# Earlier operand loads, a new deal of the first slice's products, row pairs ahead of a wait, and fewer fillers

## The chip, the cores and the metric

The kernel runs on one core of one Trainium2 chip. The metric is the device time of one launch in microseconds (us). Before the change it is 1243.12 us, the median of three runs (1238.39, 1243.12 and 1249.95).

## The reference

The reference is one transformer layer over 16 sequences of 512 tokens with 128 features: normalisation, attention with 16 heads of 8 features and relative position terms, a residual, a second normalisation and a gated feed-forward of 384 hidden features. Cut to what matters here:

```python
q, k, v = proj(Wq, bq), proj(Wk, bk), proj(Wv, bv)     # (16, 16 heads, 512, 8)
idx = clip(pos[None, :] - pos[:, None], -20, 20) + 20
attn1 = einsum('bhqd,bhkd->bhqk', q, k)
attn2 = einsum('bhqd,qkd->bhqk', q, rel_k[idx])
attn = softmax((attn1 + attn2) / sqrt(8), axis=-1)
w1 = einsum('bhqk,bhkd->bhqd', attn, v)
w2 = einsum('bhqk,qkd->bhqd', attn, rel_v[idx])
x = x + (w1 + w2).reshape(B, S, E) @ Wo.T + bo
x = x + (silu(n @ wg.T) * (n @ wu.T)) @ wd.T           # n: x normalised again
```

## The kernel before

The program has four stages, one after the other, and inside each every engine runs its own list of instructions, ordered by semaphores alone. The first sets constants. The second (`stage_project`) computes q, k and v of all 16 sequences and writes them to scratch in device memory, q and k as three bfloat16 parts whose sum is the float32 value. The third (`stage_attend`), where the change lies, computes the attention. The fourth (`stage_output`) does the output projection and the feed-forward.

**Units, pairs and chunks.** A *unit* is 128 queries of one sequence with all 16 heads: 64 units. Two units make a *pair*, 32 pairs, two pairs per sequence (batch). Per pair the four slices of 128 keys give 16 *chunks*, and the loop of each engine runs over the chunks in the same order. In a chunk TensorE computes two banks of scores (`b_s`, three banks in rotation), ScalarE exponentiates them into `b_p` (line 1125, one instruction per bank), and TensorE also does some work of other kinds beside them:

- the *row pair*: two matmuls (line 877, tile `b_a`, three banks) of all scores of two heads, of a unit that comes a pair later; VectorE takes the maximum of each row (line 1161). Row pair n starts when VectorE has released a bank (`a_used`);
- the *value products* (line 992, `b_pv<-b_p,vg`), probabilities times values, in four groups per slice. A group is four matmuls in the program, and each of those is two in the trace;
- the relative terms (lines 1009 and 1025) and the transposes of the guards (line 1040).

Chunks 0, 1, 8 and 9 hold the diagonal blocks, 2, 3, 6, 7, 10 and 11 blocks beside it (`BESIDE`), 4, 5 and 12 to 15 the far ones. Before it writes scores, TensorE waits until ScalarE has read the bank that is used again (`wait_bank`, semaphore `p_ready`): for the second bank of chunk c that is the first exponential of chunk c - 1. In the far chunks that wait stands ahead of the row pair, in `BESIDE` chunks the row pair stands between the two halves of the scores.

**The guards.** A row of the score operand q holds, beside q itself, the row's maximum and end terms, which keep the exponentials in range. They come by a chain: VectorE's maxima, GpSimd's split in parts, a transpose on TensorE, a copy on ScalarE (`b_mt`, line 1131), and two DMAs of 12 KB that SyncE issues (`guard_rows`, line 727, `q<-b_mt`). TensorE waits for them (`m_in`) before the first chunk of a unit. The guards of a pair's first unit leave in chunk 13 of the pair before, those of its second unit in chunk 2.

**The operand loads.** SyncE also loads the next sequence's operands from scratch, into the other of two buffers, in every first pair of a sequence but the first and last sequence (`ahead`: pairs 2, 4, ..., 28, 14 pairs). There are 12 pieces (line 231), for each half of the heads three of k and three of q, of 192, 128 and 64 KB. A piece of q repeats one part of q in three, two or one *slots* of rows, and reads it as often from scratch. Before, piece c is issued in chunk c, when the first scores of chunk c are ready, and the values (lines 236 and 237) follow in chunk 12. All these DMAs, the guards and the store of a finished pair (line 733) leave SyncE in the order of its list. The first row pair of a sequence, issued at the start of the pair after the loads, needs all 12 pieces (`kq_in`).

**The start of the stage.** TensorE issues 12 row pairs ahead (`FIRST`), each followed by four filler matmuls (`keep_busy`, line 1059) whose result nobody reads.

Of the kernel before, what the change touches and what calls it, by code (L numbers as in the profile page):

```python
# [36 lines left out]
K_LOAD = ((0, 0, 3), (3, 0, 2), (5, 0, 1))  # L37
Q_LOAD = ((0, 0, 3), (3, 1, 2), (5, 2, 1))
NLOAD = 2 * (len(K_LOAD) + len(Q_LOAD))
PARTS = 3  # L40
OPR = SLOTS * HD
HALF = 64
# [178 lines left out]

def load_score_operands(sp, k, d, batch, p, pieces=range(NLOAD)):

    jobs = [(name, hp, slot, part, n) for hp in range(HP) for name, table in (("kop", K_LOAD), ("qop", Q_LOAD))
            for slot, part, n in table]
    for name, hp, slot, part, n in [jobs[j] for j in pieces]:
        r = slice(HALF * hp + slot * HD, HALF * hp + (slot + n) * HD)
        rows = k["k"][p][r, :, :] if name == "kop" else k["q"][p][r, :, hp, :]
        parts = d[name][bass.ds(batch, 1)].rearrange("o c (d hh hp) t -> hp (o c) d hh t", hp=HP, hh=HH)[hp]
        src = parts[part:part + n].rearrange("c d hh t -> (c d) hh t") if name == "kop" else bc(parts[part], 0, n)  # L230
        sp.dma_start(rows, src).then_inc(k["kq_in"][p], 16)
# [414 lines left out]
def stage_attend(nc, m, k, d):  # L646
# [32 lines left out]
    kq_in, v_in = k["kq_in"], k["v_in"]  # L679
    NKQ = NLOAD  # L680
    NGD = 3
# [38 lines left out]
    with nc.Block() as block:  # L720
        @block.sync
        def _(sp):
            def guard_rows(unit):

                sp.wait_ge(s["mt_copied"], unit.v + 1)
                for hp in range(HP):
                    sp.dma_start(Q[unit.p][HALF * hp + GROW:HALF * hp + ROWS, :, hp, unit.i * P:(unit.i + 1) * P],
                                 MT[hp * 6 * HH:(hp + 1) * 6 * HH, :]).then_inc(s["m_in"], 16)

            def store(pair):  # L730

                sp.wait_ge(s["norm"], pair + 1)
                sp.dma_start(d["xo"][pair:pair + 1].rearrange("o p c -> (o p) c"), XN[pair % 2][:, :])\
                    .then_inc(xo_out[pair % 2], 16)

            for p in range(ORING):
                sp.wait_ge(k["stored"][p], 16 * NOUT * len(range(p, B, ORING)))
            load_score_operands(sp, k, d, 1, 1, range(9))
            guard_rows(Unit(0))
            load_score_operands(sp, k, d, 1, 1, range(9, NLOAD))  # L740
            load_values(sp, k, d, 1, 1)

            for pair in range(PAIRS):
                batch = pair // 2
                ahead = pair % 2 == 0 and 0 < batch < B - 1
                for c in range(CHUNKS):
                    if ahead and c < NLOAD:
                        sp.wait_ge(s["s_ready"], PB2 * pair + 2 * c + 1)
                        load_score_operands(sp, k, d, batch + 1, (batch + 1) % 2, [c])
                    if ahead and c == NLOAD:  # L750
                        sp.wait_ge(s["s_ready"], PB2 * pair + 2 * c + 1)
                        load_values(sp, k, d, batch + 1, (batch + 1) % 2)
                    if c == second_guard(pair):
                        guard_rows(Unit(2 * pair + 1))
                    if c == 11 and pair:
                        store(pair - 1)
                    if c == first_guard(pair) + 1 and pair < LAST:
                        guard_rows(Unit(2 * pair + 2))
                if pair == 8:
                    for p in range(2):  # L760
                        sp.wait_ge(xo_out[p], 32)
                if pair in (17, 19):
                    load_attention(sp, k, d, (pair - 17) // 2, (pair - 17) // 2)
                if pair in (21, 23):
                    load_input(sp, k, d, (pair - 21) // 2, (pair - 21) // 2)
            store(LAST)
# [99 lines left out]
        def _(pe):  # L866
# [13 lines left out]
            def row_pairs_ahead(pair, c):  # L880

                for n in pairs_beside(pair, c)[:1]:
                    row_pair(n)
# [5 lines left out]
            def wait_bank(pair, c, n):  # L889

                if freed(PB2 * pair + 2 * c + n):
                    pe.wait_ge(s["p_ready"], freed(PB2 * pair + 2 * c + n))
# [55 lines left out]
            def scores(pair, c):  # L948

                e, pos, g = CHUNK[c]  # L950
                if pos == 3:
                    wait_bank(pair, c, 1)
                    row_pairs_ahead(pair, c)
                    side_by_side([far_scores_of_both(pair, c, hp) for hp in range(HP)]).then_inc(s["s_ready"], 2)
                    return
                unit = Unit(2 * pair + e)
                if pos == 0 and g == 0:
                    pe.wait_ge(s["m_in"], 32 * (unit.v + 1))
                    pe.wait_ge(s["qd_ready"], NQD * (unit.v + 1))
                if pos == e:  # L960
                    for n in range(2):
                        wait_bank(pair, c, n)
                        if n == 0:
                            row_pairs_ahead(pair, c)
                        diagonal_scores(pair, c, unit, n)
                        relative_scores(pair, c, unit, n).then_inc(s["s_ready"], 1)
                    return
                wait_bank(pair, c, 1)
                if c not in BESIDE:
                    row_pairs_ahead(pair, c)  # L970
                    side_by_side([far_scores(pair, c, hp) for hp in range(HP)]).then_inc(s["s_ready"], 2)
                    return
                side_by_side([beside_scores(pair, c, hp, hp, True) for hp in range(HP)]).then_inc(s["half"], 1)
                row_pairs_ahead(pair, c)
                pe.wait_ge(s["half"], len(BESIDE) * pair + BESIDE.index(c) + 1)
                side_by_side([beside_scores(pair, c, hp, 1 - hp, False) for hp in range(HP)])
                relative_scores(pair, c, unit).then_inc(s["s_ready"], 2)
# [78 lines left out]
            def keep_busy(times):  # L1056

                for _ in range(times):
                    nc.tensor.matmul(PV[:, :], K[0][:, 0, 0:P], K[0][:, 0, :], start=True, stop=True)

            for n in range(FIRST):
                row_pair(n)
                keep_busy(4)
                if n == HH + 1:
                    pe.wait_ge(s["init"], 1)
                    guard_transpose(Unit(0))

            for pair in range(PAIRS):
                first, second = Unit(2 * pair), Unit(2 * pair + 1)
                for c in range(CHUNKS):  # L1070
                    scores(pair, c)
                    for n in pairs_beside(pair, c)[1:]:
                        row_pair(n)
                    if c == second_guard(pair):
                        guard_transpose(second)
                    if pair == 0 and c < 6:
                        keep_busy(3)
                    if pair and c in (2, 3):
                        value_products(pair - 1, 3, range(2 * (c - 2), 2 * (c - 1)))
                    if pair and c in (4, 5, 6):  # L1080
                        relative_value_sums(pair - 1, ((0,), (1, 2), (3,))[c - 4])
                    if c in (4, 6, 7):
                        relative_values(first, (4, 6, 7).index(c))
                    if c == first_guard(pair) and pair < LAST:
                        guard_transpose(Unit(2 * pair + 2))
                    if c in (10, 11, 12):
                        value_products(pair, 0, ((0,), (1, 2), (3,))[c - 10])
                    if c >= 12:
                        value_products(pair, 1 + (c - 12) // 2, range(2 * (c % 2), 2 * (c % 2) + 2))
                    if pair and c in (13, 14, 15):  # L1090
                        relative_values(second, c - 13)
                    if pair == 0 and c in (14, 15):
                        for part in ((0, 1), (2,))[c - 14]:
                            relative_values(second, part)
                    if pair == LAST:
                        if c == 3:
                            first_projection()
                        if c == 11:
                            first_row_transposes()
# [385 lines left out]
```

## Time and profile before

| | us |
|---|---|
| median of three runs | 1243.12 |
| lowest and highest run | 1238.39, 1249.95 |
| profiled execution, the whole launch | 1245.63 |
| its span, first to last instruction | 1243.6 |
| TensorE busy | 1182.3 (95%) |
| VectorE busy | 938.9 (75%) |
| ScalarE busy | 711.7 (57%) |
| GpSimd busy | 578.2 (46%) |

The profile is one execution. PE is TensorE's matmuls, PEld its weight loads, DVE VectorE, ACT ScalarE, POOL GpSimd, SPq the queue of DMA issues of SyncE. A busy PE is not a PE at its peak, since matmuls overlap. The attention stage runs from 121.67 us, the first row pair, to 1090 us, so a pair takes about 29 us.

### The profile page before, as it was taken

How to read it: one execution, taken by the hardware profiler on the slowest of the kernel's cores; microseconds unless marked ns; L12 is line 12 of the kernel's file. 1: busy time of each engine (PE TensorE's matmuls, PEld its weight loads, DVE VectorE, ACT ScalarE, POOL GpSimd, SP SyncE). 2: the span in 40 equal slices, each digit the busy share in tenths (PEclk: the TensorE clock that was granted, in tenths of full speed). 3: DMA queues.
4: the chain of work that ended last, by engine and by line, in shares of the span. 5: the costliest groups of instructions: out<-in, count | busy, mean ns of one | idle time of the engine just before them, and what ended most of it. 6: DMA issues, size and time to landing. Idle time of an engine off the chain costs nothing. (4 is left out here: it accounts for less than half of the span.)

```text
span 1243.6 us, 58027 instructions
## 1 busy us (share of the span) xinstructions
PE 1182.3 (95%) x25941; PEld 805.3 (65%) x25954; DVE 938.9 (75%) x1811; ACT 711.7 (57%) x1334; POOL 578.2 (46%) x1083
## 2 busy tenths in 40 slices
PE   5888999999999999999999999999999999999998
PEld 3555366666666666666666666666666666766675
DVE  7897777787787777777777787878887777266664
ACT  6876256666666566556666666666666666622222
POOL 5986655454445444544435454444454544122321
PEclk9999999999999999999999999999999999999999
DMA  5776201111112020202021211111111200022321
GB/s 170 228 226 209 65 4 30 51 42 38 50 34 61 19 68 13 70 9 71 16 65 30 59 36 52 48 40 54 34 53 31 67 14 9 9 72 86 94 77 51
DMA packets 92799, 76.37 MB, mean 61 GB/s; under 512 B 12744, under 2 KB 88328, under 8 KB 92552
## 3 DMA queue, kind: packets, MB, share of 16 engines
q1 hardware_dynamic: 92552, 72.67, 20.2%
q8 instruction: 205, 3.36, 1.2%
q14 instruction: 42, 0.34, 0.1%
HBM read 44.86 MB, written 26.21 MB: 57 GB/s over the span
## 5 line engine op out<-in xcount | busy, mean ns | idle before, releaser
L1161 DVE TENSOR_REDUCE b_mx<-b_a 128x1 f32<-128x512 f32 x1024 | 656.2, 682 | 188.0 <-PE b_a L877 187.6
L1125 ACT ACTIVATE b_p<-b_s 128x512 f32<-128x512 f32 x1024 | 569.7, 595 | 367.0 <-PE b_s L936 229.1
L823 POOL TENSOR_TENSOR qd<-q,one 48x512 bf16<-48x512 bf16 x256 | 266.2, 1040 | 252.4 <-PE b_s L936 233.2
L992 PE MATMUL b_pv<-b_p,vg 128*32 128x256 f32 x4096 | 276.9, 384 | 0.0
L936 PE MATMUL b_s<-qd,z 112*128 112x32 bf16 (+1 forms) x6016 | 248.6, 189 | 0.3
L877 PE MATMUL b_a<-k,q 48*128 48x512 bf16 x1024 | 199.7, 386 | 17.7 <-DMA q<-b_mt 9.8
L936 PEld LDWEIGHTS b_s<-qd,z 112*128 112x128 bf16 (+1 forms) x6016 | 204.2, 98 | 10.3 <-issue 0.6
L898 PE MATMUL b_s<-q,k 54*128 54x64 bf16 (+5 forms) x4096 | 186.4, 206 | 10.6 <-ACT b_p L1125 8.2
L898 PEld LDWEIGHTS b_s<-q,k 54*128 54x128 bf16 (+1 forms) x4096 | 111.6, 95 | 106.5 <-ACT b_p L1125 37.9
L992 PEld LDWEIGHTS b_pv<-b_p,vg 128*32 128x32 f32 x4096 | 116.2, 109 | 59.9 <-issue 20.4
L802 POOL TENSOR_TENSOR b_np<-b_db,one 128x16 bf16<-128x16 bf16 x192 | 39.1, 267 | 222.7 <-issue 186.5
L877 PEld LDWEIGHTS b_a<-k,q 48*128 48x128 bf16 x1024 | 50.7, 94 | 82.7 <-ACT b_p L1125 38.9
L945 PE MATMUL b_s<-q,k 118*128 118x64 bf16 x2048 | 104.1, 195 | 0.0
L945 PEld LDWEIGHTS b_s<-q,k 118*128 118x128 bf16 x2048 | 76.8, 98 | 28.4 <-issue 28.2
L1009 PEld LDWEIGHTS b_mi<-b_p,tvd 128*32 128x32 f32 x4096 | 75.6, 110 | 11.7 <-ACT b_mt L1131 0.9
L1009 PE MATMUL b_mi<-b_p,tvd 128*32 128x64 f32 x4096 | 81.5, 219 | 0.4 <-ACT b_mt L1131 0.4
L1025 PE MATMUL b_pv<-b_wm,red 128*32 128x128 f32 x2048 | 76.3, 277 | 0.0
L1364 ACT ACTIVATE c_sg<-c_pg 128x512 f32<-128x512 f32 x48 | 28.7, 597 | 62.5 <-PE c_pg L1327 62.5
L1168 DVE TENSOR_TENSOR b_wm<-b_mi,wmask 128x512 f32<-128x512 f32 x64 | 43.9, 686 | 23.2 <-PE b_mi L1009 23.2
L209 POOL TENSOR_TENSOR c_std<-c_mv,eps 128x4 f32<-128x4 f32 x15 | 3.0, 199 | 115.2 <-DVE c_mv L202 115.2
L1025 PEld LDWEIGHTS b_pv<-b_wm,red 128*32 128x32 f32 x2048 | 51.2, 109 | 6.6
L594 DVE TENSOR_REDUCE a_gr<-a_pr 128x16 f32<-128x640 f32 x64 | 51.4, 816 | 4.5 <-PE a_pr L368 3.1
(139 smaller groups left out, 1210.3 us busy)
## 6 DMA issues: line engine op xcount, KB each, us to landing
x<-in_x SPq DMA_DIRECT2D x24, 256.0 KB, 3.3
scratch_qop<-a_parts SPq DMA_DIRECT2D x16, 384.0 KB, 2.6
scratch_kop<-a_parts SPq DMA_DIRECT2D x16, 384.0 KB, 3.4
k<-scratch_kop SPq DMA_DIRECT2D x32, 192.0 KB
q<-scratch_qop SPq DMA_DIRECT2D x32, 192.0 KB
scratch_v<-a_vr SPq DMA_DIRECT2D x16, 256.0 KB, 3.5
k<-scratch_kop SPq DMA_DIRECT2D x32, 128.0 KB
q<-scratch_qop SPq DMA_DIRECT2D x32, 128.0 KB
```

The costliest lines, as they stand in the source:

```text
L594: nc.vector.tensor_reduce(gr[:, t, :], PR[t % 2][:, :, 0:H * REL].rearrange("p c (h r) -> p h c r", h=H), AX_XY, ALU.max).then_inc(s["relm ...
L823: nc.gpsimd.tensor_tensor(dst, src, one, ALU.mult).then_inc(s["qd_ready"], 1)
L877: nc.tensor.matmul(PA[(HP * n + hp) % NBANK][:, :], Q[p][r, hh, hp, i * P:(i + 1) * P], K[p][r, hh, :], start=True, stop=True).then_inc(s[ ...
L898: ins = nc.tensor.matmul(o_, lhs, rhs, start=first, stop=True, skip_group_check=True)
L936: ins = nc.tensor.matmul(o_[keys], k["z"][0:QROWS, x0 + keys.start:x0 + keys.stop], QD[unit.v % 2][0:QROWS, heads[0]:heads[-1] + 1, b * QB ...
L945: nc.tensor.matmul(bank(pair, c, n)[:, hh * 64:(hh + 1) * 64], K[unit.p][r, hh, unit.i * P:(unit.i + 1) * P], Q[unit.p][r, hh, :, q0:q0 + ...
L992: nc.tensor.matmul(PV[V32 * a:V32 * (a + 1), g * PT:(g + 1) * PT], v[:, side, half, t, 2 * a + g, :], PR[pos][:, 4 * a + 2 * half + g, :], ...
L1009: ins = nc.tensor.matmul(MI[r0:r0 + WB * HD, grp * H * WB:(grp + 1) * H * WB], tab[:, q0 * HD:(q0 + WB) * HD], PR[place_of(unit.pair, t)][ ...
L1025: ins = nc.tensor.matmul(o_, k["red"][:, b, half, :], w, start=False, stop=True, skip_group_check=True)
L1125: nc.scalar.activation(out, src, ACT.Exp, scale=SCALE).then_inc(s["p_ready"], 1)
L1161: nc.vector.tensor_reduce(MX[unit.v % 2][:, h:h + 1], PA[(HP * n + hp) % NBANK][:, :], AX_X, ALU.max, negate=True).then_inc(s["a_used"], 1)
L1168: nc.vector.tensor_tensor(WM[:, unit.side].rearrange("p g h q -> p (g h) q"), MI[:, :].rearrange("p (n q) -> p n q", q=WB), bc(k["wmask"][ ...
```

## The change

Four edits, all in the attention stage:

1. A table `PIECES` deals the 12 operand pieces over chunks 0 to 8 (two in chunks 4, 6 and 8), and the values leave in chunk 10, not 12.
2. The first slice's value products of a pair, done in chunks 10, 11 and 12 as one, two and one group, are done as two, one and one.
3. In the far chunks the row pair stands ahead of the wait for the score bank.
4. Behind the first four row pairs of the stage stand two filler matmuls each, not four.

```diff
+PIECES = ((0,), (1,), (2,), (3,), (4, 5), (6,), (7, 8), (9,), (10, 11))
...
-                    if ahead and c < NLOAD:
+                    if ahead and c < len(PIECES):
                         sp.wait_ge(s["s_ready"], PB2 * pair + 2 * c + 1)
-                        load_score_operands(sp, k, d, batch + 1, (batch + 1) % 2, [c])
-                    if ahead and c == NLOAD:
+                        load_score_operands(sp, k, d, batch + 1, (batch + 1) % 2, PIECES[c])
+                    if ahead and c == len(PIECES) + 1:
...
                 if pos == 3:
+                    row_pairs_ahead(pair, c)
                     wait_bank(pair, c, 1)
-                    row_pairs_ahead(pair, c)
...
+                if c not in BESIDE:
+                    row_pairs_ahead(pair, c)
                 wait_bank(pair, c, 1)
                 if c not in BESIDE:
-                    row_pairs_ahead(pair, c)
...
-                keep_busy(4)
+                keep_busy(2 if n < 4 else 4)
...
-                        value_products(pair, 0, ((0,), (1, 2), (3,))[c - 10])
+                        value_products(pair, 0, ((0, 1), (2,), (3,))[c - 10])
```

SyncE's list in pair 2, from the guards of the pair's second unit to those of the next pair, before (24x8x512 is the piece with three slots, 16x8x512 with two, 8x8x512 with one):

```order
L727 DMA q<-b_mt 6x8x128 [waits b_s_mt_copied]
L727 DMA q<-b_mt 6x8x128
L231 DMA q<-scratch_qop 24x8x512 [waits b_s_s_ready]
L231 DMA q<-scratch_qop 16x8x512 [waits b_s_s_ready]
L231 DMA q<-scratch_qop 8x8x512 [waits b_s_s_ready]
...
L231 DMA q<-scratch_qop 24x8x512 [waits b_s_s_ready]
L231 DMA q<-scratch_qop 16x8x512 [waits b_s_s_ready]
L231 DMA q<-scratch_qop 8x8x512 [waits b_s_s_ready]
L733 DMA scratch_xo<-b_xn 128x256 [waits b_s_norm]
L236 DMA vr<-scratch_v 128x512 [waits b_s_s_ready]
L237 DMA vg<-scratch_guard 128x128
L727 DMA q<-b_mt 6x8x128 [waits b_s_mt_copied]
```

The same stretch in the change (its line numbers are one higher):

```order
L728 DMA q<-b_mt 6x8x128 [waits b_s_mt_copied]
L728 DMA q<-b_mt 6x8x128
L232 DMA q<-scratch_qop 24x8x512 [waits b_s_s_ready]
L232 DMA q<-scratch_qop 16x8x512 [waits b_s_s_ready]
L232 DMA q<-scratch_qop 8x8x512
...
L232 DMA q<-scratch_qop 24x8x512 [waits b_s_s_ready]
L232 DMA q<-scratch_qop 16x8x512 [waits b_s_s_ready]
L232 DMA q<-scratch_qop 8x8x512
L237 DMA vr<-scratch_v 128x512 [waits b_s_s_ready]
L238 DMA vg<-scratch_guard 128x128
L734 DMA scratch_xo<-b_xn 128x256 [waits b_s_norm]
L728 DMA q<-b_mt 6x8x128 [waits b_s_mt_copied]
```

The pieces keep their order. The third piece of each kind shares the wait of the second, the store has moved behind the values, and what the remaining waits wait for is up to three chunks earlier, which the rows do not print. The first query piece still follows the same guards and still waits for chunk 3.

TensorE's list in pair 1, chunks 10 to 12 of a pair, before (L992 is the value products, x3 and x7 the rest of one and two groups; L877 the row pair; L898 the scores; the first fence row is chunk 10's relative scores):

```order
L936 MATMUL b_s<-qd,z 32x8x2 x10
L992 MATMUL b_pv<-b_p,vg 32x256 [waits b_s_p_ready,b_s_xt_ready]
L992 MATMUL b_pv<-b_p,vg 32x256 x3
L898 MATMUL b_s<-q,k 128x64 [waits b_s_p_ready]
...
L936 MATMUL b_s<-qd,z 32x8x2 x10
L992 MATMUL b_pv<-b_p,vg 32x256 [waits b_s_p_ready,b_s_xt_ready]
L992 MATMUL b_pv<-b_p,vg 32x256 x7
L877 MATMUL b_a<-k,q 128x512 [waits b_s_a_used,b_s_p_ready]
L877 MATMUL b_a<-k,q 128x512
L898 MATMUL b_s<-q,k 128x256 x4
```

In the change:

```order
L937 MATMUL b_s<-qd,z 32x8x2 x10
L994 MATMUL b_pv<-b_p,vg 32x256 [waits b_s_p_ready,b_s_xt_ready]
L994 MATMUL b_pv<-b_p,vg 32x256 x7
L899 MATMUL b_s<-q,k 128x64 [waits b_s_p_ready]
...
L937 MATMUL b_s<-qd,z 32x8x2 x10
L994 MATMUL b_pv<-b_p,vg 32x256 [waits b_s_p_ready,b_s_xt_ready]
L994 MATMUL b_pv<-b_p,vg 32x256 x3
L878 MATMUL b_a<-k,q 128x512 [waits b_s_a_used]
L878 MATMUL b_a<-k,q 128x512
L899 MATMUL b_s<-q,k 128x256 [waits b_s_p_ready]
L899 MATMUL b_s<-q,k 128x256 x3
```

Four matmuls have moved from ahead of chunk 12's row pair to ahead of chunk 11's scores, and the wait for ScalarE (`p_ready`) has moved from the row pair to the scores behind it. The row pair keeps its wait for VectorE (`a_used`).

## Rows read from the trace of the kernel before

**Rows 1.** page, busy time of each engine
```profile
PE 1182.3 (95%) x25941; PEld 805.3 (65%) x25954; DVE 938.9 (75%) x1811; ACT 711.7 (57%) x1334; POOL 578.2 (46%) x1083
```

**Rows 2.** timeline, PE, first row pair of pairs 2, 9, 10, 15, 16, 30: start, us, instruction
```profile
204.56 0.39 PE L877 MATMUL b_a<-k,q 48*128 48x512 bf16 x2
...
410.41 0.39 PE L877 MATMUL b_a<-k,q 48*128 48x512 bf16 x2 [1.53 <-DMA q<-b_mt]
...
440.02 0.39 PE L877 MATMUL b_a<-k,q 48*128 48x512 bf16 x2
...
588.71 0.39 PE L877 MATMUL b_a<-k,q 48*128 48x512 bf16 x2 [1.40 <-DMA q<-b_mt]
...
617.59 0.39 PE L877 MATMUL b_a<-k,q 48*128 48x512 bf16 x2
...
1027.80 0.39 PE L877 MATMUL b_a<-k,q 48*128 48x512 bf16 x2
```

**Rows 3.** waits of PE from 141 to 1070 us: total us, times, longest
```profile
PE b_a L877 <- DMA q<-b_mt: 9.8, 12, 1.5
PE b_s L898 <- ACT b_p L1125: 8.0, 33, 0.4
```

**Rows 4.** timeline, SyncE's queue, pairs 13 and 14: start, us, issue
```profile
552.36 1.51 SPq L727 DMA_DIRECT2D q<-b_mt  x2
...
566.01 3.15 SPq L231 DMA_DIRECT2D q<-scratch_qop  x3
...
575.24 4.11 SPq L231 DMA_DIRECT2D q<-scratch_qop  x3
...
581.29 1.61 SPq L727 DMA_DIRECT2D q<-b_mt  x2
```

**Rows 5.** windows: stretch, length, PE, PEld, DVE, ACT, POOL, clock, DMA share, GB/s
```profile
576.00:577.00 1.00, 1.00 (x36) 0.65 (x34) 0.96 (x5) 0.65 (x2) 0.00 (x0) 1.00 0.14 47
...
579.00:579.80 0.80, 0.80 (x16) 0.21 (x6) 0.65 (x2) 0.69 (x2) 0.72 (x2) 1.00 0.19 63
...
586.00:587.00 1.00, 1.00 (x32) 0.66 (x34) 1.00 (x2) 0.98 (x2) 0.00 (x0) 1.00 0.14 45
...
752.60:753.40 0.80, 0.80 (x31) 0.55 (x26) 0.77 (x4) 0.45 (x2) 0.00 (x0) 1.00 0.09 31
```

**Rows 6.** timeline, pair 15, chunks 10 to 12: start, us, instruction, idle before
```profile
606.99 0.42 PE L992 MATMUL b_pv<-b_p,vg 128*32 128x256 f32 x3
...
607.27 0.60 ACT L1125 ACTIVATE b_p<-b_s 128x512 f32<-128x512 f32 x1 [0.35 <-PE b_s L936]
...
607.91 0.17 PEld L898 LDWEIGHTS b_s<-q,k 51*128 51x128 bf16 x8 [0.72 <-ACT b_p L1125]
...
608.67 0.42 PE L992 MATMUL b_pv<-b_p,vg 128*32 128x256 f32 x3
...
608.74 0.65 DVE L1161 TENSOR_REDUCE b_mx<-b_a 128x1 f32<-128x512 f32 x1
...
608.95 0.60 ACT L1125 ACTIVATE b_p<-b_s 128x512 f32<-128x512 f32 x1 [0.59 <-PE b_s L936]
...
609.72 0.10 PEld L877 LDWEIGHTS b_a<-k,q 48*128 48x128 bf16 x2 [0.41 <-ACT b_p L1125]
...
609.95 0.39 PE L898 MATMUL b_s<-q,k 51*128 51x256 bf16 x4
```

**Rows 7.** start of the stage: timeline of DVE, and of PE at pair 0
```profile
128.90 7.75 DVE L1161 TENSOR_REDUCE b_mx<-b_a 128x1 f32<-128x512 f32 x12 [0.58 <-PE b_a L877]
...
141.07 0.39 PE L877 MATMUL b_a<-k,q 48*128 48x512 bf16 x2 [0.71 <-DMA q<-b_mt]
```

**Rows 8.** windows: the stage's start and the start of pair 9
```profile
121.70:127.80 6.10, 6.10 (x17) 1.47 (x18) 4.32 (x7) 0.00 (x0) 5.81 (x5) 0.50 0.42 118
...
138.10:139.10 1.00, 1.00 (x6) 0.33 (x6) 0.97 (x2) 0.00 (x0) 0.92 (x2) 1.00 0.11 34
...
411.50:414.80 3.30, 3.30 (x78) 2.82 (x75) 1.91 (x4) 1.79 (x3) 0.00 (x0) 0.50 0.00 0
```

## The prediction

> **What bounds the kernel now.** I read the page's busy row first: TensorE is busy for 95% of the span, no other engine above 75% [rows 1]. So a microsecond counts where TensorE waits, or where its own work shrinks. The change takes work from it only in the fillers at the start of the stage, so its other edits can pay only out of waits.
>
> The second view is the timeline, cut into pairs by the first row pair of each [rows 2]. An undisturbed pair is 617.59 - 588.71 = 28.88 us. From pair 2 to pair 30 are 28 pairs and 1027.80 - 204.56 = 823.24 us; 28 × 28.88 = 808.64. What all disturbances cost together is therefore 14.6 us, 1.2% of the launch, and that is the most that the loads can be worth.
>
> The third view, the waits, names most of it: 9.8 us in 12 waits of the row pair that opens a pair, each released by a guard DMA (`q<-b_mt`), and 8.0 us in 33 waits of the scores for ScalarE [rows 3]. The first kind stands at the end of pairs that load operands (410.41 and 588.71 are starts of pairs behind such a one [rows 2]). The second is partly hidden, since it is counted on matmuls and many of them overlap.
>
> **Edit 1, the loads.** What holds the guards? In the SyncE queue the odd pair 13 issues its guards at 552.36, and the load pair 14 at 581.29, 28.9 us later, at the same place in the pair [rows 4]. Behind the guards of 552.36 the next pair shows no wait; behind those of 581.29 TensorE stands for 1.40 us, until 588.71 [rows 2], 7.4 us after the issue. What lies between are the six q pieces, issued at 566.01 and 575.24 [rows 4]. The windows show what they do to the DMA engines: at 576 to 577, with only the first three under way, the share is 0.14 of 16, some 2.2 engines; at 579.0 to 579.8, with the second three issued too, 0.19, some 3.0; at 586 to 587 again 0.14 [rows 5]. Six pieces thus occupy about the engines that three did: the second three do not run beside the first, they stand behind them on the same two or three engines, and the guards stand behind all. From some 2 us after 566.01 until 587 these engines are busy all the time. Total work over few engines then sets when the guards land, and issuing pieces 9 to 11 three chunks earlier only lengthens their stay in the queue. The first q piece, which opens this work, keeps its chunk. What can be gained is the time in which the queue runs dry between the sets. I found one such place, in pair 20, where the share sinks to 0.09 at 752.6 to 753.4 [rows 5]; the other load pairs stay at 0.13 or more between the sets. That is some 0.3 to 0.8 us of one pair. Bounds: 0, and 14.6 us if the guards were to land in time in all 14 load pairs. I take 1.0 us over all pairs, near the lower end, because a rise of 0.8 engines is far from the 2.2 more that a second set on its own engines would give.
>
> On this the Trainium skill, "DMA: Bandwidth & Descriptors", section "Why a DMA increments its semaphore by 16 and not by 1", has a rule: an issue from a hardware queue is spread over the largest number up to 16 that divides the slowest dimension on both sides, and it is the lowest-numbered engines that carry it. By it a piece of three slots would run on three engines and one of two slots on two, always the same lowest ones. By that rule the term is 1.0 us; by the other end of the rows it is 14.6. The share of 0.19 agrees with the rule, though no row numbers the engines.
>
> The values leave in chunk 10 instead of 12, and now ahead of the store of the pair before. Nobody waits for them before the next pair's chunk 10: nothing, covered by most of a pair. SyncE itself: the twelve issues remain twelve, and three of its waits go. The guards of chunk 13 stand behind the same number of issues, all of which left earlier: nothing.
>
> **Edits 2 and 3, the deal and the row pair.** Here the timeline of pair 15 is followed [rows 6]. Chunk 10's eight value products (trace matmuls) begin at 606.99. The next weight load, the scores of chunk 11, stands at 607.91 after 0.72 us of idle time, released by the exponential that ended at 607.27 + 0.60 = 607.87. In chunk 11 sixteen products begin at 608.67 and the next weights come at 609.72 after 0.41, though the exponential (608.95 + 0.60 = 609.55) and the maximum (608.74 + 0.65 = 609.39) were over: 0.41 is the ordinary drain behind value products, and the excess in chunk 11 is 0.72 - 0.41 = 0.31 us, the upper bound of this gain.
>
> With the new deal: sixteen products take 609.72 - 608.67 = 1.05 to the next weights, so chunk 11 starts at 606.99 + 1.05 = 608.04, 0.12 late against the exponential's 607.92. Its products begin 608.67 - 607.91 = 0.76 later, at 608.80. Weight loads of eight ended 0.20 after the first (607.91 - 0.72 - 606.99) and those of sixteen 0.64 after (609.72 - 0.41 - 608.67), so eight need 0.20 + 0.41 = 0.61: chunk 12 can start at 609.41. Its row pair needs VectorE's 609.39 plus the usual 0.05, so it starts at about 609.45. The scores behind it need the first exponential of chunk 11, which is itself 0.12 later: 609.55 + 0.12 + 0.06 = 609.73, and the row pair fills the time up to there. Before, these scores began at 609.95. The gain is 0.22 us per pair, between 0 and 0.31. Without edit 3 the row pair would also wait until 609.73 and the scores come 0.23 behind it, at 609.96, so the two edits pay only together.
>
> In the 14 load pairs TensorE merely meets the guards 0.22 earlier and waits longer. The other 18 pairs keep it: 18 × 0.22 = 4.0 us (0 to 5.6). Elsewhere in the far chunks the row pair's new place changes which of two instructions comes first; where the exponential is not late it is worth nothing, and where VectorE is late (its waits are not in the list of rows 3) the order before would have been better. I put that at 0.
>
> **Edit 4, the fillers.** At 121.7 to 127.8 the granted clock is 0.50 (the level of 1.2 GHz), TensorE is busy throughout and VectorE 4.32 of 6.10 us [rows 8]. Eight fillers fewer let VectorE's maxima start closer together; its idle time there, 1.78, is the most that it can gain. From 128.90 on it reduces twelve in a row [rows 7] and passes a gain on to the first guards. But at 138.1 to 139.1 the queue is still at 0.11 [rows 8], on the level of the load pairs, and guards that leave sooner stand behind it. Pair 0 started at 141.07 on a DMA [rows 7]. I take half, 0.9 us; the lower bound is 0, if the clock rises later by what VectorE gains.
>
> **Sum.** 1.0 + 4.0 + 0.9 = 5.9 us. The profiled execution took 1245.63, 2.5 more than the median of 1243.12; 1245.63 - 5.9 = 1239.7, and against the median 1237.2. With the terms at their bounds (0, and 1.0 + 5.6 + 1.8 = 8.4) this case runs from 1234.7 to 1243. About 1% (12 us) is what a measurement of this kernel can tell from no change.
>
> **Rival A, the loads are relieved.** If the second three pieces run on engines of their own, or the guards pass them, the waits of 9.8 us go [rows 3], and up to the 14.6 of all disturbances; the 0.22 then counts in the load pairs too, 14 × 0.22 = 3.1. With edits 2 to 4 that is 4.9 + 3.1 + 9.8 = 17.8 to 22.6 faster, 1220 to 1225. For it speaks that the waits stand behind just those pieces; against it the 0.19 [rows 5].
>
> **Rival B, slower by the clock.** At the start of pair 9 TensorE waited 1.53 us [rows 2], and the granted clock was then 0.50 for 3.3 us [rows 8]; that pair took 440.02 - 410.41 = 29.61, 0.73 above 28.88. Pair 15 waited 1.40 and took 28.88 with no such loss. So waits of this length may be followed by the low level or not, and edits 2 and 3 lengthen them by 0.22. If that and guards that land a little later bring it about behind all 12 waits, the price is 12 × 0.8 = 9.6 against the gain of 5.9: 1247. It decides from 8 further drops. Against it: the mean wait is 9.8 / 12 = 0.82, so most stay far below 1.40 even with 0.22 more.
>
> **Chances.** Main case 0.70, A 0.25, B 0.05. Faster by over 1% (below 1231) is A, with 0.26 when a little of the main case's far end is added; slower by over 1% (above 1255.5) needs more than B, 0.04; the rest, 0.70, is within 1%. The range reaches from 1222, inside A, to 1246, just short of B's time.
>
> **What the next profile shows.** Right: the opening waits on `q<-b_mt` remain 10 to 13 us in sum, and load pairs stay about 1 us (14.6 / 14) longer than the others; the DMA share stays about 0.14 until the guards, without its 0.19 in between; the 0.72 ahead of chunk 11's scores becomes 0.41, and undisturbed odd pairs take 28.66; pair 0 starts near 140.2. Wrong: the opening waits vanish (A), or windows behind them at clock 0.50 multiply (B); or the row pair of chunk 12 waits for VectorE and the pairs stay at 28.88, so that edits 2 and 3 are worth nothing.

## The result, and the profile after

The change makes the kernel slightly slower: 1248.34 us (median of 20 runs, 1242.7 to 1251.93) against 1243.34 (20 runs of the kernel before), a ratio of 1.0037 with a 95% interval of 1.0022 to 1.0052. The forecast was 1222 to 1246 us, and a gain. The profiled execution took 1251.26 us, 5.6 over that of before. (In the experiments the ratio leaves out executions over 1.5% above a kernel's fastest; in e3 these were six of twelve, the profiled one among them, so its ratio and its median differ.)

The busy row answers to [rows 1]: TensorE is still the bound.

```profile
PE 1190.0 (95%) x25933; PEld 806.9 (65%) x25946; DVE 938.3 (75%) x1811; ACT 711.6 (57%) x1334; POOL 578.1 (46%) x1083
```

The timeline of PE, first row pairs of pairs 2, 15, 16, 17 and 30 (start, us, instruction), against [rows 2]:

```profile
204.08 0.39 PE L878 MATMUL b_a<-k,q 48*128 48x512 bf16 x2
...
585.46 0.39 PE L878 MATMUL b_a<-k,q 48*128 48x512 bf16 x2 [0.91 <-DMA q<-b_mt]
614.13 0.39 PE L878 MATMUL b_a<-k,q 48*128 48x512 bf16 x2
645.69 0.39 PE L878 MATMUL b_a<-k,q 48*128 48x512 bf16 x2
...
1032.52 0.39 PE L878 MATMUL b_a<-k,q 48*128 48x512 bf16 x2
```

An undisturbed pair takes 614.13 - 585.46 = 28.67 us (28.66 in most), as predicted. But the load pair 16 takes 31.56, and pairs 2 to 29 take 828.44, of which 28 × 28.66 = 802.5 are undisturbed work. What disturbs has grown from 14.6 to 26.0 us: 11.4 more, 6.2 back from the shorter pairs, together the 5.2 us that lie between 823.24 and 828.44. Cut by place (starts of the row pairs of each chunk, with the median of the odd pairs as yardstick):

| us, 28 pairs | before | after |
|---|---|---|
| end of load pairs (chunk 15, wait for the guards) | 10.0 | 9.2 |
| inside load pairs (chunks 0 to 14) | 3.0 | 14.5 |
| odd pairs | 1.7 | 2.2 |

So in sum the guards' wait hardly moved, and the loss is inside the load pairs. The waits of PE from 141 to 1070 us (total us, times, longest) name it; they answer to [rows 3]:

```profile
PE b_a L878 <- DMA q<-b_mt: 8.4, 9, 1.5
PE b_s L946 <- issue: 2.6, 2, 1.6
PE b_s L937 <- issue: 2.2, 3, 1.1
PE b_s L899 <- issue: 1.9, 2, 1.4
```

The 8.0 us on ScalarE are gone, and "issue" has come: TensorE stands, and no semaphore holds it. Six such stands of 0.55 to 1.56 us, 6.6 us in sum, lie in chunks 8 to 10 of load pairs; the kernel before had one, of 0.52. The one of pair 16, in the timeline of PE, stops four matmuls short of the end of one group of scores:

```profile
630.31 0.29 PE L946 MATMUL b_s<-q,k 118*128 118x64 bf16 x4
631.67 0.29 PE L946 MATMUL b_s<-q,k 118*128 118x64 bf16 x4 [1.07 <-issue]
```

In such a place the next instruction itself may be missing. The DMA view shows a queue of its own for instructions (before it carried 205 packets, 3.36 MB: 16 KB each, one per 256 of the 52,000 instructions of PE and PEld). If a late packet makes a stand, the stand must come where a block of 256 ends. It does: from pair 2 on, the 17 traces of this case hold 58 "issue" stands of 0.2 us and more, and the one that packet number n ends comes, every time, after exactly 180 + 256 × n instructions. So TensorE stands for want of instructions. In pair 16, between 628.9 and 629.1, such a fetch starts:

```profile
q8 instruction: 1, 0.02, 38.2%
```

This packet took 1.22 us, until 630.23, and TensorE went on 1.44 us later. The other five stands end 1.27 to 1.60 us after the end of the fetch ahead of them, and the one of the kernel before 1.55 after. Counted in instructions, the fetches of odd pairs start when TensorE is 154 to 282 instructions past 256 times the number of earlier fetches. Those ahead of the six stands start at 312 to 380, and their block is needed at 436: too late. There is little time to lose. From the start of such a fetch until TensorE goes on 2.7 to 3.2 us pass, and in the quickest stretch of an odd pair TensorE runs through a block of 256 in 3.4 us (median 4.7).

What they come late among, the windows show (columns: length, PE, PEld, DVE, ACT, POOL, clock, DMA share, GB/s). Of after, pair 16, and two stretches right behind a stand:

```profile
628.10:629.10 1.00, 1.00 (x25) 0.77 (x25) 1.00 (x3) 0.73 (x2) 0.42 (x3) 1.00 0.61 57
691.10:694.10 3.00, 3.00 (x66) 2.45 (x65) 2.05 (x5) 1.47 (x3) 0.00 (x0) 0.56 0.21 66
869.00:872.00 3.00, 3.00 (x72) 2.52 (x69) 1.44 (x3) 1.19 (x2) 0.09 (x1) 0.50 0.23 72
```

and of before, a window of pair 16 with about as busy DMA engines:

```profile
630.50:631.60 1.10, 0.72 (x29) 0.51 (x22) 1.06 (x2) 0.58 (x2) 0.00 (x0) 1.00 0.56 150
```

In the first window the DMA engines are busy for 0.61 of the time and move 57 GB/s; before, 0.56 moved 150. Rows of 1 KB that mostly take 0.05 us in the window of before take 0.15 to 0.3 here: slow rows. And behind four of the six stands (pairs 16, 18, 22 and 24) the granted clock fell to 0.50, the level of 1.2 GHz: in these pairs 4.65 us of stands cost 11.1 us. In the two others (pairs 8 and 28) it stayed at 1.00, and 1.92 us of stands cost 2.5. The other eight load pairs make 0.9 of the 14.5.

SyncE's queue shows what has moved together, pair 16 of after:

```profile
621.82 2.21 SPq L232 DMA_DIRECT2D q<-scratch_qop  x3
624.07 2.96 SPq L232 DMA_DIRECT2D k<-scratch_kop  x3
627.74 6.90 SPq L232 DMA_DIRECT2D q<-scratch_qop  x3
```

and of before (there from 617.59 on, 3.46 later):

```profile
625.28 2.82 SPq L231 DMA_DIRECT2D q<-scratch_qop  x3
629.19 4.44 SPq L231 DMA_DIRECT2D k<-scratch_kop  x3
634.85 4.04 SPq L231 DMA_DIRECT2D q<-scratch_qop  x3
```

Six pieces leave within 5.2 us (621.82 to 627.03) instead of 8.4, shortly ahead of the fetch at 629.01.

The start of the stage, windows of after and of before, at the first pair:

```profile
141.00:145.00 4.00, 3.67 (x54) 2.00 (x52) 2.59 (x6) 1.19 (x2) 0.00 (x0) 0.62 0.72 122
```

```profile
141.00:145.00 4.00, 3.74 (x74) 2.56 (x76) 2.91 (x5) 1.20 (x2) 0.86 (x1) 1.00 0.27 81
```

Pair 0 starts 18.27 us after the stage's first row pair, 1.13 earlier than before, and behind a longer wait for its guards (timeline of PE; [rows 7] has 0.71):

```profile
139.95 0.39 PE L878 MATMUL b_a<-k,q 48*128 48x512 bf16 x2 [1.27 <-DMA q<-b_mt]
```

It then takes 35.25 us in place of 34.38, with a granted clock of 0.62 at 141 to 145.

### The profile page after: what moved, and what is told of

It reads as the page before. It is cut to its first block and busy times, and to the rows that moved or that the text cites. A ratio compares the mean times of both kernels' runs of the same rounds, so it can differ in the third digit from the quotient of the medians.

```text
span 1249.2 us, 57825 instructions
## 1 busy us (share of the span) xinstructions
PE 1190.0 (95%) x25933; PEld 806.9 (65%) x25946; DVE 938.3 (75%) x1811; ACT 711.6 (57%) x1334; POOL 578.1 (46%) x1083
## 5 line engine op out<-in xcount | busy, mean ns | idle before, releaser
L994 PE MATMUL b_pv<-b_p,vg 128*32 128x256 f32 x4096 | 279.8, 387 | 0.0
```

The lines of the kernel that those rows point to most:

```text
L994: nc.tensor.matmul(PV[V32 * a:V32 * (a + 1), g * PT:(g + 1) * PT], v[:, side, half, t, 2 * a + g, :], PR[pos][:, 4 * a + 2 * half + g, :], ...
```

## The experiments

The kernel before was run beside each on the same chip. PIECES is the table of the change: one bracket per chunk; pieces 0 to 2 and 6 to 8 are k, 3 to 5 and 9 to 11 q with three, two and one slots. The edits are cut to their main lines; the chunk of the values goes with the table.

**e1, edit 1 undone; e2, edit 1 alone.** Which part makes the loss?

```diff
 e1: the changed kernel
...
-    load_score_operands(sp, k, d, batch + 1, (batch + 1) % 2, PIECES[c])
+    load_score_operands(sp, k, d, batch + 1, (batch + 1) % 2, [c])
...
 e2: the kernel before, with the opposite edit
```

> The changed kernel with edit 1 alone undone: one operand piece per chunk again, values in chunk 12. Theory (crowded loads): in the changed kernel the pieces of chunks 4 to 6 land together, the fetches of TensorE's instructions, which are DMAs too, come late among them, and TensorE stands for want of instructions in chunks 8 to 11 of load pairs, with the clock at half behind each stand. So without edit 1 the 'issue' stands of 0.9 to 1.6 us go, edits 2 to 4 keep what they gave (28.66 per undisturbed pair), and the time is 1238 to 1240 against 1243.3 of the kernel before. Rival 1 (edits 2 and 3 make TensorE run out of instructions or wait longer at a pair's opening, and the clock falls there): the time stays at 1246 to 1249, with the stands still there.

> The kernel before with edit 1 alone. Theory (crowded loads): the 'issue' stands of about 1 us appear in some six of the 14 load pairs, chunks 8 to 11, and the time is 1250 to 1254, that is 8 to 10 us over the kernel before. Rival 1 (edits 2 and 3 are to blame): no such stands, 1242 to 1245.

e1: 1243.24 against 1245.63, ratio 0.997 (0.9952 to 0.9988); inside load pairs 3.0 us as before, no stand over 0.32. e2: 1254.08 against 1245.63, ratio 1.0077 (1.0051 to 1.0104); stands of up to 1.8 us, 9.4 us inside load pairs and 12.1 in the opening waits (10.0 before). Edit 1 alone makes the loss, about 9.6 us, and edits 2 to 4 gain some 3.7. Rival 1 falls. As a time e1 missed its 1238 to 1240; these were expected against a median of 1243.3, so as a gain of 3 to 5 us, and 3.7 is within that.

**e5, k's pieces close together; e6, q's close together and k's later.** Which pieces?

```diff
 both: the changed kernel
-PIECES = ((0,), (1,), (2,), (3,), (4, 5), (6,), (7, 8), (9,), (10, 11))
 e5, values in chunk 12
+PIECES = ((0,), (1,), (2,), (3,), (4,), (5,), (6, 7, 8), (), (), (9,), (10,), (11,))
 e6, values in chunk 10
+PIECES = ((0,), (1,), (2,), (3,), (4, 5), (9,), (10, 11), (6,), (7,), (8,))
```

> The changed kernel with edit 1 undone except that the second half's three k pieces leave together in chunk 6 (7 and 8 were in chunks 7 and 8); q's pieces as in the kernel before. Theory (crowd): three k pieces on 8 to 16 DMA engines at once, beside q's, hold up a fetch of TensorE's instructions in the part of a pair where it runs through them fastest: 'issue' stands of over 0.5 us in at least three load pairs, 3 to 8 us over the changed kernel with edit 1 undone (1243.24), that is 1246 to 1251. Rival 3 (what delays the fetches is q's merged pieces, not k's): no such stands, 1240 to 1245.

> The changed kernel with q's pieces as early as there or earlier (4 and 5 together in chunk 4, 9 in chunk 5, 10 and 11 together in chunk 6) and the second half's k pieces one each in chunks 7, 8 and 9. Theory (crowd of k's pieces): the stands of the changed kernel go, the opening waits stay at 8 to 10 us, since the same bytes stand ahead of the guards on the same engines: 1238 to 1243. Rival 3 (q's merged pieces delay the fetches): the stands stay, 1246 to 1252.

e5: 1253.82, ratio 1.008 (1.0051 to 1.0109), above the 1246 to 1251 expected. Its profiled execution, at 1247.51, has two stands of over 0.5 us where three were expected, one of 0.79 and this one of pair 24 (timeline of PE):

```profile
867.22 0.22 PE L946 MATMUL b_s<-q,k 118*128 118x64 bf16 x2 [1.13 <-issue]
```

By place, it loses more in the opening waits (14.3 us, 7.8 in e1) than inside the load pairs (7.9, 3.0 in e1). So close k pieces do bring stands, but this run shows it weakly. e6 missed: 1279.48, ratio 1.0311 (1.0266 to 1.0357). As expected, the stands of over 0.6 us were gone, which speaks against rival 3: q's merged pieces by themselves don't make them. But the opening waits, expected at 8 to 10 us, came to 28.6, and ten odd pairs behind them took 29.4 to 30.9. The waits of PE, and the window of 4 us ahead of the guards' issue in pair 14:

```profile
PE b_a L878 <- DMA q<-b_mt: 28.6, 14, 2.9
```

```profile
588.40:592.40 4.00, 4.00 (x76) 1.83 (x73) 3.25 (x7) 2.51 (x7) 3.02 (x3) 1.00 1.02 101
```

All 16 engines are busy for 4 us at 101 GB/s: k's pieces and the values, behind six q pieces still in the queue, run in slow rows (half of those of 1 KB take over 0.2 us). The jam has moved from the fetches to the guards.

**e3, a slot per DMA.** Does q run on few engines?

```diff
 the changed kernel
...
+        if name == "qop":
+            for j in range(n):
+                one = slice(HALF * hp + (slot + j) * HD, HALF * hp + (slot + j + 1) * HD)
+                sp.dma_start(k["q"][p][one, :, hp, :], parts[part]).then_inc(k["kq_in"][p], 16)
...
```

> The changed kernel with each q piece of three or two slots issued as one DMA per slot (12 q DMAs of 64 KB per sequence in place of 6), same bytes in the same order. Theory (a q piece of several slots runs on as few DMA engines as it has slots, and the guards stand behind it): one slot runs on eight engines, the q pieces are through in a few us instead of 19, the opening waits on the guards (8 to 10 us) go, load pairs take nearly 28.7; if the instruction fetches are no longer late either, 1224 to 1228; if the crowd in chunks 4 to 6 stays, 1230 to 1238. Rival 2 (the guards are late for another reason, such as the number of issues ahead of them): the opening waits stay or grow, 1246 to 1252.

Missed as a time: median 1245.31 (1228.17 to 1260.18, 12 runs) against 1245.63; the six executions that the ratio keeps give 0.9932 (0.99 to 0.9964). In the profiled one (1249.98) the opening waits of the load pairs are gone, all of them: the guards were late because of q's few engines, and rival 2 falls. The gain was eaten by the longest stands of all, seven of 0.8 to 3.6 us. Timeline of PE, and a window ahead of it:

```profile
754.62 0.26 PE L904 MATMUL b_s<-q,k 54*128 54x64 bf16 x3 [3.63 <-issue]
```

```profile
748.00:750.00 2.00, 2.00 (x61) 1.52 (x61) 1.97 (x6) 1.51 (x3) 0.00 (x0) 1.00 0.56 68
```

Some nine engines (0.56 of 16) now do what two or three did (0.14 to 0.19 [rows 5]), in this window at 68 GB/s in place of 45 to 63: more engines brought hardly more speed there. By the rule of the Trainium skill that the prediction cites ("DMA: Bandwidth & Descriptors", section "Why a DMA increments its semaphore by 16 and not by 1") a piece of one slot runs on eight engines. The share of 0.56 is near that.

**e4, e7, e9, e12: other orders, one piece per chunk.**

```diff
 e4, e7, e9: the changed kernel; e12: the kernel before with e9's table
+e4: PIECES = ((3,), (0,), (1,), (4,), (5,), (9,), (10,), (11,), (2,), (6,), (7,), (8,))
+e7: PIECES = ((5, 11), (0,), (1,), (3,), (4,), (9,), (10,), (2,), (6,), (7,), (8,))
+e9: PIECES = ((3,), (5, 11), (), (4,), (9,), (10,), (0,), (1,), (2,), (6,), (7,), (8,))
```

> The changed kernel with one piece per chunk in another order: q's three-slot piece in chunk 0, two pieces of k, then the other five of q in chunks 3 to 7, the other four of k in chunks 2 and after (8 to 11), values in chunk 13. Theory (the two or three engines that carry q are busy for 19 us without a gap, and only their start matters): begun nine us earlier, they are through before the guards leave, the opening waits go, and since no two pieces are issued together TensorE's fetches are not late: 1224 to 1230. Against it: the guards of the second unit, issued in chunk 2, now stand behind q's first pieces and may be late for chunk 8, up to 2 us in each load pair (1245 and more). Rival 2 (the guards are late for another reason): the opening waits stay, 1238 to 1242.

> The changed kernel with the two one-slot q pieces in chunk 0, two k pieces in chunks 1 and 2, the four large q pieces one each in chunks 3 to 6, and the other k pieces in chunks 7 to 10, values in chunk 12. Theory: the engines that carry q's large pieces start right behind the guards of the second unit, which so stand behind nothing, and are through before the guards of the next pair leave; no two large pieces land together. So neither the waits in chunk 5 that the order with q first had (5.5 us) nor the opening waits: 28.7 to 28.9 per load pair, 1228 to 1233. Against it: the opening waits return in part (each up to 0.5 us), 1234 to 1240.

> The changed kernel in the order with q first, but with the two one-slot q pieces in chunk 1, nothing in chunk 2, the three other q pieces in chunks 3 to 5, and all six k pieces in chunks 6 to 11, values in chunk 13. Theory: what held the guards of the second unit in the order with q first (5.5 us in chunk 5) was q's three-slot piece and two k pieces ahead of them; here only the first of these and 16 short rows per engine are, so these waits shrink to 0 to 2 us, the opening waits stay away: 1229 to 1233 against 1234.7 of that order. Against it: in the kernel that put three k pieces behind all of q, k's rows ran at 0.2 to 0.3 us in place of 0.05 and the guards came later still; if six k pieces behind q do that, the opening waits come back at 1 us and more per load pair, 1245 to 1270.

> The kernel before with the operand loads alone in the best order found (q's three-slot piece in chunk 0, the one-slot ones in chunk 1, q's others in 3 to 5, k in 6 to 11), edits 2 to 4 undone. Theory: the loads' worth and that of edits 2 to 4 add up: of the 15.7 us, some 4 to 6 come from edits 2 to 4, so 1231 to 1235 here, undisturbed pairs 28.88. Rival: the gain needs edits 2 to 4 as well, 1238 and more.

e4: 1234.68, ratio 0.992 (0.9898 to 0.9943), above the 1224 to 1230 expected: the opening waits are gone, but waits for the second unit's guards have come (5.5 us in 11, the longest 1.1; behind the row pair of chunk 5). e7: 1236.52, ratio 0.9943 (0.9924 to 0.9962), in the worse of its two ranges: in its profile the opening waits of the load pairs are all back, 7.8 us (7.1 in e1). **e9: 1228.38, ratio 0.9876 (0.9852 to 0.99), faster than both kernels.** Its waits of PE:

```profile
PE b_s L899 <- issue: 1.4, 2, 1.0
PE b_s L899 <- DMA q<-b_mt: 1.0, 1, 1.0
...
PE b_a L878 <- DMA q<-b_mt: 0.4, 1, 0.4
```

Of the 26.0 us of disturbance in the change 6.1 are left. e12: 1237.02, ratio 0.9941 (0.9917 to 0.9965), some 7.3 us. That is above the 1231 to 1235 expected; with the 3.7 of e1 it makes 11 of e9's 15.4 us, and the intervals leave it open whether the two gains add up.

**e8, edit 2 alone,** one profiled run of the kernel before with the new deal.

```diff
-                        value_products(pair, 0, ((0,), (1, 2), (3,))[c - 10])
+                        value_products(pair, 0, ((0, 1), (2,), (3,))[c - 10])
```

> The kernel before with edit 2 alone (two, one, one groups), the row pair still behind the wait for the bank. By the prediction's working the scores of chunk 12 come at 609.96 against 609.95 before: an undisturbed pair keeps 28.88 us (28.84 to 28.90), so that edits 2 and 3 pay only together. Rival: edit 2 alone brings the 0.22, 28.66.

Undisturbed pairs take 28.88, as worked out. In the timeline of pair 15 the weight load of chunk 11's scores now waits only for the drain, and the 0.72 stands ahead of chunk 12's row pair:

```profile
603.24 0.17 PEld L898 LDWEIGHTS b_s<-q,k 51*128 51x128 bf16 x8 [0.41 <-ACT b_p L1125]
...
604.92 0.10 PEld L877 LDWEIGHTS b_a<-k,q 48*128 48x128 bf16 x2 [0.72 <-ACT b_p L1125]
```

**e10, e11, e13 to e15: loads that nobody reads, in odd pairs.** Is a crowd on the DMA engines enough?

```diff
 e11, the kernel before
...
+                    if pair % 2 and 2 < pair < LAST - 1 and c in (4, 5, 6):
+                        sp.wait_ge(s["s_ready"], PB2 * pair + 2 * c + 1)
...
+                        load_nobody_reads(sp, batch, (2 * c - 8, 2 * c - 7))
...
 e10: the same in chunks 3 to 6, with pieces 3, 4 and 5, 6, 7 and 8 and rows of 224 bytes (e11: 1,024)
```

> The kernel before, with five more loads in 14 odd pairs (3 to 29), into a tile that nobody reads: pieces of the shapes 3 (chunk 3), 4 and 5 (chunk 4), 6 (chunk 5), 7 and 8 (chunk 6), as the changed kernel issues them in load pairs, with rows of 224 bytes in place of 1,024. No engine waits for them. Theory (crowd): TensorE's fetches come late although nothing needs these loads: 'issue' stands of 0.3 us and more in chunks 5 to 11 of odd pairs, where the kernel before has none, and 2 to 8 us more in time (less than the 8 to 10 of edit 1 alone, since the rows are short). Rival 4 (the stands of the changed kernel come from something that waits for the operands or from the order on TensorE, not from DMA crowding): no stand in odd pairs, 1243 to 1246.

> The kernel before, with six more one-slot loads of q (64 KB, rows of 1,024 bytes) in 14 odd pairs (3 to 29), two each in chunks 4, 5 and 6, into rows of the operand buffers that no matmul reads. No engine waits for them. In the run with short rows no row of an odd pair took over 0.15 us and no stand came, so the theory is now narrower: it is slow rows, as in the changed kernel (12.6 engine-us in rows of over 0.15 us in us 8 to 16 of a load pair, against 7.1 before), that hold up TensorE's fetches. Theory: these loads make such rows in odd pairs and with them 'issue' stands of 0.3 us and more in chunks 5 to 11, where the kernel before has none in odd pairs; 2 to 15 us more in time. If no slow rows appear, no stand either, 1243 to 1246, and the case stays as it is. Rival 4 (the stands need something that waits for the operands): slow rows, but no stand.

> A second profiled execution of the kernel with six one-slot loads in each of 14 odd pairs. If crowding alone holds up the fetches, an execution of 1246 us or more shows 'issue' stands in odd pairs in chunks 5 to 11, with odd pairs of over 29.2 us among them, and the clock at half behind them; one below 1244 shows none. If the loads in odd pairs do nothing by themselves, odd pairs stay at 28.88 in every execution and a slow one loses its time in load pairs.

> A third profiled execution of the same kernel, with the same two outcomes: stands in odd pairs if it takes 1246 us or more (crowding alone), or none there whatever its time.

> A fourth profiled execution of the same kernel, with the same two outcomes: stands in odd pairs if it takes 1246 us or more (crowding alone), or none there whatever its time.

e10 missed: 1243.43, ratio 0.9998 (0.9978 to 1.0018), and no stand in an odd pair. But short rows made no jam: none of these loads' rows took over 0.06 us. e11 made one (37 engine-us of slow rows per odd pair); here its pair 11 in a window:

```profile
481.00:483.00 2.00, 1.85 (x54) 1.49 (x54) 2.00 (x4) 1.12 (x3) 0.75 (x4) 1.00 0.56 50
```

Yet its profile (1242.18) and the three further ones (1241.46, 1242.82, 1239.76) show no stand of 0.3 us in odd pairs, and the fetches there start at most 314 instructions past the count (271 in the odd pairs of before). The median of ten runs is 1249.5, ratio 1.0055 (1.0022 to 1.0088). So in these four executions a jam of one-slot loads doesn't by itself hold up the fetches for long, and where the longer executions, up to 1259.21 us, lose their time no profile caught: whether a jam alone is enough is not settled. That the stands need k's pieces among q's fits e1, e2, e5 and e6, but the trace does not say which DMA engine serves a fetch, so why these pieces hold it up stays open. (k's pieces with long rows were not tried in odd pairs.)

## Why the prediction was wrong

- **Edits 2 and 3 were right** in mechanism and size: 28.66 was forecast for a pair and came, and e8 confirms that edit 2 alone brings nothing (edit 3 alone was not run). In the timeline of after, pair 15, the scores of chunk 11 wait only for the drain and those of chunk 12 follow the row pair; these rows answer to [rows 6]:

```profile
604.80 0.17 PEld L899 LDWEIGHTS b_s<-q,k 51*128 51x128 bf16 x8 [0.41 <-ACT b_p L1127]
...
606.21 0.10 PEld L878 LDWEIGHTS b_a<-k,q 48*128 48x128 bf16 x2 [0.45 <-DVE b_mx L1163]
606.48 0.11 PEld L899 LDWEIGHTS b_s<-q,k 51*128 51x128 bf16 x4 [0.18 <-ACT b_p L1127]
```

  Of the 5.9 us forecast, 4.9 were for edits 2 to 4. e1 measures 3.7 (1.5 to 6.0) for the three, so that part holds.
- **Edit 4** was forecast at 0.9, and about nothing is left. The first guards came 1.13 us earlier, but TensorE waited longer for them, 1.27 in place of 0.71, and the granted clock then fell to 0.62 in 141 to 145 us, where it had been 1.00; pair 0 took 0.87 longer. The clock fell so in seven of the eight profiles with fewer fillers and in none of the nine with the old ones. From the stage's first row pair to pair 1 the eight took 53.0 to 54.3 us (median 53.62), the nine 53.6 to 53.8 (median 53.73; one, e12, 57.5, with a fall of the clock later in pair 0). The lower bound of 0 was right by luck: its reason was a clock that rises later, but the clock rose as early as before (0.96 after 0.97 in 127.8 to 134) and fell again.
- **Edit 1 is the step that failed:** the term of +1.0 us with "Bounds: 0, and 14.6 us if the guards were to land in time". Both bounds counted the guards alone, so no price below nothing was thought of. That the guards would hardly come earlier was right (opening waits 9.2 after 10.0 us; in pairs 16, 18, 22 and 24 TensorE itself came 2.2 to 3.5 us late and met no wait, in the ten others the waits grew from 7.9 to 9.2). Wrong was that issuing the pieces earlier "only lengthens their stay in the queue": they meet other pieces, their rows get slow, and guards and loads are not the only users of the DMA engines. TensorE's own instructions come by DMA; a late block costs 0.55 to 1.56 us and then, in four of six cases, clock. e2 measures the term at a loss of 9.6 us (6.4 to 13.0), where +1.0 was taken.
- **Rival B** had the clock as price, but at the wrong place: behind opening waits. There the clock fell twice before (pairs 9 and 13, so of its twelve drops two were in the 1243 already) and once after (pair 27, behind a wait of 1.48 us; the pair took 30.79). That its 1247 lies near the measured 1248.34 is luck. (In e6, where the opening waits grew, it acted as described: a clock of 0.59 in 600.5 to 603.5, behind a wait of 2.10 at 599.64.) The profile of before held a hint at the real price: an "issue" wait of 0.52 us in load pair 20. Its fetch started at 259 past the count, within what odd pairs show; but TensorE ran through the 177 instructions that it had left in 2.5 us, and 3.03 passed from the fetch's start until it went on.
- **Rival A** was possible after all, by an order that the change doesn't have (e4, e9). Of the 9.8 us that it hoped for, 0.71 was the wait of pair 0 [rows 7], which no load pair makes; the eleven others sum to 9.1.

The Trainium skill, "Runtime: NRT & Kernel Launch", section "Instruction fetch mechanics", says that a sequencer fetches its program in blocks of 16 KiB, 256 instructions, by a DMA queue of its own while it executes the block before, and that the cost is mostly hidden. The blocks agree with this trace (16,384 bytes, 204 of them, and stands only where one ends). That the cost is hidden holds in the odd pairs; in the load pairs of the change it was 6.6 us of stands, and the measurement decides.

## What to carry to other kernels

Before a load is moved, ask who else uses the DMA engines in that stretch, the instruction queue among them. A wait put down to "issue" in the middle of a straight run of matmuls may be a late fetch: here each of them came at the same count of instructions, taken modulo 256, and ended 1.2 to 2.0 us behind the end of an instruction packet. In this kernel the best order started the transfer that occupies two or three engines early and let the wide pieces follow one at a time (e9). A moved transfer can cost as well as gain, so its lower bound is not 0.

## What the runs showed of the hardware

Busy DMA engines do not mean moving bytes: a share of 0.56 to 0.61 moved 150 GB/s in the window of before, where one piece left per chunk, and 50 to 68 in the windows of after, e3 and e11, where several left close together (rows of 1 KB at 0.1 to 0.3 us in place of 0.05).

Slow rows (over 0.15 us) and stands go together only roughly. Summed over the packets of the traces, in us 8 to 16 of a load pair, there were 7.1 engine-us of slow rows before, 6.8 in e1, 12.6 after, 12.9 in e2, 16.2 in e5 and 27.5 in e3; the stands of 0.2 us and more came to 0.5, 0.9, 6.8, 4.7, 2.6 and 15.2 us. e11 had 37 in its odd pairs and no stand of 0.3 us there.

TensorE's instructions came in blocks of 256, each fetched while the one ahead of it ran: in the odd pairs of after a fetch started 154 to 282 instructions past the count, and its block was needed at 436 (58 stands in 17 traces).
